# LayerNorm's inverse deviations on GpSimd, and the edge cells behind the eighth weight split, in a graph-attention block

**Profile.** One profiled execution on the slowest core, in us unless ns is written; L12 is line 12 of the kernel. 1 busy time (PEld: TensorE's weight loads), 2 busy tenths in 40 slices (PEclk: granted clock), 3 DMA queues, 4 the chain that ended last, 5 costly groups with the idle time before them and its releaser, 6 DMA issues.

```text
span 349.8 us, 5234 instructions
## 1 busy us (share of the span) xinstructions
PE 325.4 (93%) x1886; PEld 298.0 (85%) x1887; DVE 262.5 (75%) x481; ACT 175.6 (50%) x288; POOL 178.8 (51%) x177
## 2 busy tenths in 40 slices
PE   0699999999999999999999999999999999998980
PEld 0698998888999999999999989999998888887640
DVE  4999899775477676958998477687768853698785
ACT  2932653343334355554334488777989833304500
POOL 6499794767777677300286446446476640000012
PEclk9999999999999999999999999999999999999997
DMA  7776736373635464853334540433053300000004
GB/s 303 251 239 242 262 109 209 121 243 120 197 105 182 142 195 130 298 219 116 125 123 148 154 131 0 107 105 88 25 162 106 120 2 0 1 2 0 2 13 167
DMA packets 18648, 46.01 MB, mean 132 GB/s; under 512 B 4048, under 2 KB 9024, under 8 KB 18624
## 3 DMA queue, kind: packets, MB, share of 16 engines
q1 hardware_dynamic: 14464, 38.69, 33.8%
q10 hardware_dynamic: 1952, 4.59, 4.0%
q0 software_dynamic: 2208, 2.42, 2.4%
HBM read 38.58 MB, written 3.96 MB: 122 GB/s over the span
## 4 chain that ended last, share of the span: by engine, by line
PE 79%; DVE 11%; POOL 4%; ACT 3%; issue 1%; DMA 1%; DVEq 0%; ACTq 0%; POOLq 0%
PE psum L479 22%; PE psum L481 21%; PE psum L480 21%; PE psum L618 5%; PE psum L583 2%; POOL w_lo L381 2%; PE psum L584 2%; PE psum L758 2%; DVE ffn_out L1371 1%; DVE pT_lo L1223 1%; DVE rows L1258 1%; DVE extremes L1269 1%; DMA rows<-x_rows 1%; DVE rows L1380 1%; DVE stats L1261 1%
## 5 line engine op out<-in xcount | busy, mean ns | idle before, releaser
L425 POOL DMA_INDIRECT layer<-staged x48 | 55.8, 1163 | 22.0 <-issue 10.7
L795 ACT ACTIVATE w_hi<-raw 128x1024 fp32r<-128x1024 f32 x56 | 58.6, 1054 | 16.6 <-PE psum L481 15.7
L479 PE MATMUL psum<-xT_hi,w_hi 128*128 128x384 f32 x192 | 65.0, 339 | 2.0 <-DVE xT_lo L1041 1.2
L480 PE MATMUL psum<-xT_lo,w_hi 128*128 128x384 f32 x192 | 64.7, 337 | 0.0
L481 PE MATMUL psum<-xT_hi,w_lo 128*128 128x384 f32 x192 | 64.7, 337 | 0.0
L998 DVE TENSOR_TENSOR w_lo<-raw,w_hi 128x1024 fp32r<-128x1024 f32 x38 | 50.5, 1336 | 11.0 <-ACT w_hi L795 10.7
L381 POOL TENSOR_TENSOR w_lo<-raw,w_hi 128x1024 fp32r<-128x1024 f32 x18 | 46.3, 2580 | 9.2 <-ACT w_hi L795 6.1
L451 POOL TENSOR_SCALAR probs<-probs,row_inv 128x384 f32<-128x384 f32 x48 | 27.3, 588 | 38.8 <-DVE row_inv L1092 38.8
L843 ACT ACTIVATE yT_hi<-psum,bias 128x384 fp32r<-128x384 f32 x24 | 14.0, 583 | 59.6 <-PE psum L481 59.6
L479 PE MATMUL psum<-yT_hi,w_hi 128*128 128x384 f32 x128 | 43.3, 338 | 0.0
L480 PE MATMUL psum<-yT_lo,w_hi 128*128 128x384 f32 x128 | 43.1, 337 | 0.0
(11 more groups left out here) (176 smaller groups left out, 711.2 us busy)
## 6 DMA issues: line engine op xcount, KB each, us to landing
raw<-weights SPq DMA_DIRECT2D x56, 512.0 KB, 3.6
ffn_raw<-w_gate_up ACTq DMA_DIRECT2D x6, 512.0 KB, 4.5
layer<-picked SPq DMA_DIRECT2D x3, 576.0 KB, 7.2
rows<-x_rows SPq DMA_DIRECT2D x3, 512.0 KB, 4.2
k_hi<-k_hi SPq DMA_DIRECT2D x16, 96.0 KB, 3.1
k_lo<-k_lo SPq DMA_DIRECT2D x16, 96.0 KB, 3.2
ffn_raw<-w_down ACTq DMA_DIRECT2D x4, 352.0 KB, 5.3
out_rows<-rows SPq DMA_DIRECT2D x5, 256.0 KB, 2.1
```

The lines of the kernel that those rows point to most:

```text
L425: pool.indirect_dma_start(layers[g], bass.IndirectOffsetOnAxis(ap=staged[b][:, 0, g:g + 1], axis=0), staged[b][:, 1, g:g + 1], None).then_ ...
L479: pe.matmul(out_ap, a_hi, b_hi, start=first, stop=False)
L480: pe.matmul(out_ap, a_hi, b_lo, start=False, stop=False)
L795: act.activation(w_hi[:, r, :], raw[r][:], ACT.Copy).then_inc(hi_split, 1)
```

**Old kernel.**

- median of three runs: 351.52 us (351.32 to 352.11)
- the profiled execution, its time / its span: 351.5 us / 349.8 us
- TensorE matmul busy: 325.4 us (93%)
- VectorE / ScalarE / GpSimd busy: 262.5 / 175.6 / 178.8 us
- chain that ended last, by engine: PE 79%, DVE 11%, POOL 4%, ACT 3%

**Computes.**

```python
h = layernorm(x)                                   # (x - mean) / sqrt(var + 1e-5)
q, k, v = h @ wq.T + bq, h @ wk.T + bk, h @ wv.T + bv
q2, k2, v2 = q @ wiq.T + biq, k @ wik.T + bik, v @ wiv.T + biv   # per head: 384 x 64
mask[src, dst] = softplus(type_weights)[edge_type - 1]           # -inf without an edge; diagonal filled
x = x + softmax(q2 @ k2.T / 8 + mask) @ v2 @ wo.T + bo
x = x + ffn(layernorm(x))                          # 8-bit fake-quantised gate, up and down
```

**Change tried.** GpSimd computes the inverse deviations of tiles 0 and 1 of the first LayerNorm, by a power of -0.5 and a Newton step, and the shift of tile 0. VectorE normalises tiles 1 and 2; ScalarE normalises tile 0 and takes only the root of tile 2, directly from the variance with a scaled argument and a bias. VectorE's own inverse has one operation fewer, and the variance with its epsilon is written in negative form after `bn_aggr` has already signalled `var_ready`; this form serves the second LayerNorm too. The cells of the edges stand behind low part 7 instead of low part 2.

```diff
+ROOT_BY = 2.0 ** (2.0 / 3.0)
...
+            pool.memset(root_bias[:], ROOT_BY * EPS).then_inc(bias_set, 1)
+            pool.memset(minus_half[:], -0.5)
...
+            def inverse_std(m):
+                y, plus, negative, h, u = (newton[:, i, m:m + 1] for i in range(5))
+                pool.wait_ge(var_ready, m + 1)
+                step(pool.tensor_scalar(plus, mean_var[:, m, 1:2], EPS, 1.0, ALU.add, ALU.mult))
+                pool.tensor_scalar(negative, mean_var[:, m, 1:2], EPS, -0.5, ALU.add, ALU.mult)
+                step(pool.tensor_tensor(h, plus, minus_half[:], ALU.pow))
+                step(pool.tensor_tensor(u, h, h, ALU.mult))
+                step(pool.tensor_tensor(u, u, negative, ALU.mult))
+                step(pool.tensor_scalar(u, u, 1.5, 1.0, ALU.add, ALU.mult))
+                pool.tensor_tensor(y, u, h, ALU.mult).then_inc(scale_ready, 1)
+
+            inverse_std(0)
+            pool.wait_ge(scale_ready, 1)
+            step(pool.tensor_tensor(newton[:, 5, 0:1], mean_var[:, 0, 0:1], newton[:, 0, 0:1], ALU.mult))
+            pool.tensor_scalar(newton[:, 5, 0:1], newton[:, 5, 0:1], -1.0, 1.0, ALU.mult, ALU.mult).then_inc(std_ready, 1)
+            inverse_std(1)
...
-            pool.wait_ge(norm_last_ready, 1)
-            for u in range(3):
+            pool.wait_ge(norm_ready[NT - 1], 1)
+            for u in range(POOL_FIRST):
                 low_part(u)
             pool.wait_ge(edges_landed, 16 * 5)
...
-            for u in range(3, POOL_FIRST):
-                low_part(u)
...
-            root(0, 0)
-            normalise(0)
-            root(0, 1)
+            act.wait_ge(bias_set, 1)
+            act.wait_ge(std_ready, 1)
+            act.activation(normed[:, 0, :], rows[:, 0, :], ACT.Identity, bias=newton[:, 5, 0:1],
+                           scale=newton[:, 0, 0:1]).then_inc(norm_ready[0], 1)
+            root(0, 2)
             high_part(0)
-            root(0, 2)
-            normalise(1)
...
             def variance(n, m):
-                step(dve.bn_aggr(mean_var[:, m, :], stats[:, m, 0:4 if n and m == NT - 1 else 2, :]))
-                dve.tensor_scalar(newton[:, 2, m:m + 1], mean_var[:, m, 1:2], EPS, None, ALU.add).then_inc(var_ready, 1)
+                dve.bn_aggr(mean_var[:, m, :], stats[:, m, 0:4 if n and m == NT - 1 else 2, :]).then_inc(var_ready, 1)
...
             def inverse_std(n, m):
-                step(dve.reciprocal(y, root))
-                step(dve.scalar_tensor_tensor(out=t, in0=y, scalar=-0.5, in1=y, op0=ALU.mult, op1=ALU.mult))
-                step(dve.tensor_tensor(u, t, v, ALU.mult))
-                step(dve.scalar_tensor_tensor(out=y, in0=u, scalar=1.5, in1=y, op0=ALU.add, op1=ALU.mult))
+                step(dve.reciprocal(h, root))
+                step(dve.scalar_tensor_tensor(out=u, in0=h, scalar=h, in1=negative, op0=ALU.mult, op1=ALU.mult))
+                step(dve.scalar_tensor_tensor(out=y, in0=u, scalar=1.5 * ROOT_BY ** 0.5, in1=h, op0=ALU.add, op1=ALU.mult))
...
-            for m in range(NT + 1):
+            for m in range(NT):
+                dve.wait_ge(x_landed[m], 16)
+                dve.bn_stats(stats[:, m, 0, :], rows[:, m, 0:HALF])
+                step(dve.bn_stats(stats[:, m, 1, :], rows[:, m, HALF:F]))
+                variance(0, m)
+            negative_variance(0, NT - 1)
+            dve.wait_ge(scale_ready, 2)
+            normalise_x(1)
+            inverse_std(0, NT - 1)
+            normalise_x(NT - 1)
...
                 variance(1, m)
+                negative_variance(1, m)
```

More of the change, by code:

```diff
@@ L75, in gnn_ffn @@
         newton = sb("newton", [P, 6, NT], F32)
+        root_bias = sb("root_bias", [P, 1], F32)
+        minus_half = sb("minus_half", [P, 1], F32)
         neg_max = sb("neg_max", [P, 2, NT], F32)
@@ L174, in gnn_ffn @@
         mask_ready = sem("mask_ready")
+        bias_set = sem("bias_set")
         var_ready = sem("var_ready")
@@ L177, in gnn_ffn @@
         std_ready = sem("std_ready")
-        norm_ready = sem("norm_ready")
-        norm_last_ready = sem("norm_last_ready")
+        scale_ready = sem("scale_ready")
+        norm_ready = [sem(f"norm_ready{m}") for m in range(NT)]
         norm_turned = sem("norm_turned")
@@ L396, in _ @@
             step(pool.tensor_tensor(cell_value[:, 1, :].bitcast(F32), edge_value[:, 0, :], edge_value[:, 2, :], ALU.add))
-            for u in range(3, POOL_FIRST):
-                low_part(u)
-            pool.wait_ge(norm_ready, NT - 1)
+            for m in range(NT):
+                pool.wait_ge(norm_ready[m], 1)
             pool.wait_ge(bo_landed, 16)
@@ L485, in _ @@
                 m, c = n // 2, n % 2
[L486 to L489, removed]
+                pe.wait_ge(norm_ready[m], 1)
                 for j in range(4):
@@ L799, in root @@
                 act.wait_ge(var_ready, NT * n + m + 1)
[L800 to L805, removed]
-            root(0, 0)
-            normalise(0)
-            root(0, 1)
+                act.activation(newton[:, 1, m:m + 1], mean_var[:, m, 1:2], ACT.Sqrt, bias=root_bias[:], scale=ROOT_BY) \
+                    .then_inc(root_ready, 1)
+            act.wait_ge(bias_set, 1)
[3 more added lines that the diff above has]
+            root(0, 2)
             high_part(0)
-            root(0, 2)
-            normalise(1)
             for n in range(2 * NT):
@@ L956, in _ @@
             act.activation(clip[:, 1, :], clip[:, 0, :], ACT.Sigmoid).then_inc(softplus_exp, 1)
-            act.wait_ge(std_ready, NT)
+            act.wait_ge(std_ready, 2)
             act.activation(normed2[:, NT - 1, :], rows[:, NT - 1, :], ACT.Identity, bias=newton[:, 5, NT - 1:NT],
@@ L1000, in variance, with negative_variance, normalise_x @@
             def variance(n, m):
-                step(dve.bn_aggr(mean_var[:, m, :], stats[:, m, 0:4 if n and m == NT - 1 else 2, :]))
-                dve.tensor_scalar(newton[:, 2, m:m + 1], mean_var[:, m, 1:2], EPS, None, ALU.add).then_inc(var_ready, 1)
-            def inverse_std(n, m):
-                y, root, v, t, u = (newton[:, i, m:m + 1] for i in range(5))
-                dve.wait_ge(root_ready, NT * n + m + 1)
-                step(dve.reciprocal(y, root))
-                step(dve.scalar_tensor_tensor(out=t, in0=y, scalar=-0.5, in1=y, op0=ALU.mult, op1=ALU.mult))
-                step(dve.tensor_tensor(u, t, v, ALU.mult))
-                step(dve.scalar_tensor_tensor(out=y, in0=u, scalar=1.5, in1=y, op0=ALU.add, op1=ALU.mult))
-            def normalise_last():
-                m = NT - 1
+                dve.bn_aggr(mean_var[:, m, :], stats[:, m, 0:4 if n and m == NT - 1 else 2, :]).then_inc(var_ready, 1)
+            def negative_variance(n, m):
+                dve.wait_ge(var_ready, NT * n + m + 1)
+                dve.tensor_scalar(newton[:, 2, m:m + 1], mean_var[:, m, 1:2], -1.0, -EPS, ALU.mult, ALU.add) \
+                    .then_inc(dve_step, 1)
+                steps[0] += 1
+            def inverse_std(n, m):
+                y, root, negative, h, u = (newton[:, i, m:m + 1] for i in range(5))
+                dve.wait_ge(root_ready, NT * n + m - 1)
+                step(dve.reciprocal(h, root))
+                step(dve.scalar_tensor_tensor(out=u, in0=h, scalar=h, in1=negative, op0=ALU.mult, op1=ALU.mult))
+                step(dve.scalar_tensor_tensor(out=y, in0=u, scalar=1.5 * ROOT_BY ** 0.5, in1=h, op0=ALU.add, op1=ALU.mult))
+            def normalise_x(m):
                 dve.tensor_scalar(normed[:, m, :], rows[:, m, :], mean_var[:, m, 0:1], newton[:, 0, m:m + 1],
-                                  ALU.subtract, ALU.mult).then_inc(norm_last_ready, 1)
+                                  ALU.subtract, ALU.mult).then_inc(norm_ready[m], 1)
             def shift(m):
```

**After the run.** The edit hardly moved the run time (+0.34%).

The changed kernel takes 353.19 us, the kernel before 352.14 us (medians of 20 runs each): a ratio of 1.0034, 95% interval 1.0022 to 1.0045, so it is slower by a third of a per cent. In the profiled execution the span grows from 349.8 to 351.4 us, by 1.6 us. The executions of one kernel lie up to some 2 us apart (before 351.30 to 353.44 us, after 353.10 to 354.69 us), so a profiled execution can lie beside the median.

A forecast was written before the change was run, and what follows sets the result against it. TensorE was taken to bound the kernel; 0 at the start, -0.7 us at unit 3 and some -0.5 us in the second LayerNorm gave -1.2 us, or 350.3 us, shaded to 350.4 us, range 349.5 to 351.9 us.

The forecast's parts named there:

- I take 0 for the start.: Before unit 0: the first LayerNorm's new chain was the open term, put at no gain or loss.
- the end of its chain: First LayerNorm: GpSimd's 16 small operations after the first variance, about 0.25 us each, end near 9.8 us.
- the table load: Start: a new load for the root behind ScalarE's first normalisation may eat the gain there; no size given.
- With the cells behind low part 7 this wait goes: -0.7 us: Unit 3: TensorE's wait for GpSimd's low part, which stands behind the edge cells, goes; -0.7 us.
- Some -0.5 us: Second LayerNorm: 0.17 us less per inverse plus 0.02 us issue (tiles 0, 1), 0.17 us epsilon (tile 2).
- The delayed indirect stores: After the edge cells: stores come later, but the mask is wanted only in K's stage; no effect at the end.
- The rival named for a slower kernel: Start: GpSimd's operations take about 0.45 us each, unit 0 some 2.7 us later, 353.0 us; slower by over 0.2%: 0.13.

The follow-up runs named there:

- the old start: The changed kernel with roots, inverses and normalisations of the first LayerNorm as in the kernel before: 350.00 us, 0.9941 of before.

**Why the prediction was wrong.**

The forecast was 350.4 us, a gain of 1.1 us on the 351.52 us known then, from a sum of -1.2 us; measured were 353.19 us against 352.14. The main cause lies outside its sum, which took the pace of TensorE's matmuls as unchanged. The change declares two new tiles of 128x1 (`root_bias`, `minus_half`), and every tile declared after them, the operands xT and yT among them, begins 64 bytes further in its partition. There each unit of 24 matmuls (128x384, float32) takes 4.24 us, where 20 of 32 units took 4.16 us before. Two experiments show it. The kernel before with two unused tiles at that spot, and no instruction changed, ran all units at 4.24 us and took 355.44 us, 1.0071 of before (1.0045 to 1.0097); 1.66 us of this are the pace in its trace, and a fall of TensorE's clock near the end adds to it. The changed kernel with the two constants in one tile, so that the operands lie 32 bytes nearer, ran all units at 4.16 us and took 350.50 us, 2.7 us less than the change as made and 0.994 of before (0.9916 to 0.9963). On the trace the pace costs the changed kernel 1.67 us; the rest, +1.26 us at the start, -0.93 us up to unit 3 and -0.37 us in the second LayerNorm, cancels. The span of the profiled execution thus grew by 1.6 us, the medians by 1.05 us. Why the place matters, and which operand, was not tried.

Point by point:

- "I take 0 for the start." This is the term of the sum that failed; it measured +1.26 us (unit 0 from 16.18 to 17.44 us). GpSimd's operations were judged nearly right: 9.8 us was forecast for the end of its chain, 10.78 us measured, since a dependent operation comes every 0.27 us and the power takes 0.58 us. But the table load, named and then given no price, came twice, 1.28 us each: ahead of ScalarE's first normalisation and ahead of the root of tile 2. With a root on a scratch tile as ScalarE's first operation, unit 0 started at 16.22 us, so without the loads the 0 would have been right; at one place of the operands this took the kernel from 350.50 to 348.68 us, 1.29 us of it at unit 0. The Trainium skill, "ScalarE: Activation LUTs", section "Table sets: the hidden batching unit", says that cheap functions such as identity are in every table set; the trace agrees, since behind the early root the normalisation needed no load. The order decides: identity first loaded a set without the root.
- "With the cells behind low part 7 this wait goes: -0.7 us", that is TensorE's wait at unit 3 for a low part that GpSimd made behind the edge cells. The wait went, but the term doesn't add to a late start: 1.26 us of delay would have hidden it anyway. With the cells put back, the changed kernel took 353.44 us, 0.25 us more, and that low part was ready at 30.00 us, while the changed kernel reaches unit 3 at 30.23 us. Moved alone in the kernel before, with the early start, the cells brought 1.5 us (350.65 us), part of it pace.
- "Some -0.5 us" in the second LayerNorm: right in kind, and 0.37 us in the traces (18.90 to 18.53 us). The root went from 0.20 to 0.29 us, as it takes scale and bias from the new form, and one of the two VectorE operations left takes 0.23 us instead of 0.17. A run of this part alone could not confirm it, as a table load fell on its path.
- The delayed indirect stores cost nothing, as forecast: TensorE's waits have no row that goes back to the mask.
- The rival named for a slower kernel, small operations of 0.45 us each on GpSimd, was wrong: they took 0.19 us, and 0.27 us with their step. That its 353.0 us lies next to the 353.19 us measured is luck.

What the change's own instructions are worth is shown in part only. At the place of the operands that the change gave them it took 353.19 us, against 355.44 us for the kernel before moved by 64 bytes. In the profiles 0.42 us of that lie ahead of the first rows of WO and 0.39 us in the second LayerNorm; most of the rest goes with the fall of the clock in the latter, and the shortest executions of the two do not differ (353.10 and 353.08 us). At the place 32 bytes nearer the kernel before was not run, and the changed kernel at the old place was not tried.

**What to carry to other kernels.**

Before explaining a small change of time by waits, compare the pace of the matmuls between waits, for example by the evictions of equal units; where it differs without a wait, look at what the change did to the addresses of the operands in SBUF, the memory that holds the tiles. Here two constants in one tile instead of two were worth 2.7 us; declaring new small tiles at the end, so that nothing moves, was not tried. When ScalarE's first function moves, look which table it loads, and put the function that needs its own table first, on scratch data. A wait taken away behind a start that comes later is not a gain of its own.

**What the runs showed of the hardware.**

The pace of matmuls of float32, 128x384, took three values with the place of xT, yT and the other tiles declared behind the new ones (the split weights did not move): all 32 units at 4.16 us (173 ns a matmul) with 32 bytes added, 4.24 us (177 ns) with 64 bytes, 4.21 to 4.23 us with 96 bytes, found in four, three and two programs; with none added, 4.24 us in Q and 4.16 us in K within one execution. The Trainium skill, "SBUF — State Buffer", section "Operand start alignment", gives legal starts as multiples of the element size and says of its runs that they "timed nothing"; all four places here are legal, and they are not equally fast. That V and Q, which read the same xT, differed at the old place shows that the place is not all; unit 2 of V took 4.24 us there in the kernel before and 4.16 us with the cells moved alone. In the kernel before the pace rose only where the matmuls had been interrupted, behind the wait of 0.7 us at unit 3 of V and behind 0.84 us of transposes between units 0 and 1 of Q2; those between units 0 and 1 of Q left it at 4.24 us. This stays open.

VectorE's low part of 128x1024 took 3.31 us when it ran into GpSimd's additions of the same width (0.91 us of wait for TensorE) and 1.30 us in the kernel with the cells alone, where it came earlier.

TensorE's granted clock from 322 to 333 us had a mean of 0.84, so a part of it at 1.2 instead of 2.4 GHz, in four of the eleven profiles: the kernel before moved by 64 bytes, and the kernels with the cells alone, the old start, and the second LayerNorm alone. Each of these executions took 2.1 to 2.5 us more than the shortest of its kernel; in the other seven profiles the mean was 1.00. What sets the fall off is not shown: TensorE had been busy for 2.5 to 4.0 of the 4 us before, and for 2.6 to 4.0 of them in the other seven.
